# A two-layer graph kernel on eight cores: VectorE makes single masks between the fitting and the parts of the late products

## The chip, the cores and the metric

The kernel runs as one program on the eight cores of one Trainium2 chip, one batch element to each core. Its time is the device time of the slowest core in microseconds (us). Each core has TensorE (PE, with its weight loads shown apart as PEld), VectorE (DVE), ScalarE (ACT), GpSimd (POOL) and SyncE (SP), which issues the transfers. The engines run in order and meet at semaphores.

## What is computed

Layer 0 is chunked masked attention over 2048 nodes with a residual and two layer norms; the change doesn't touch it. Layer 1 is a graph attention layer with four heads of 64 features, cut here to what matters:

```python
Wh = (h @ W).reshape(B, N, 4, 64)
e = s_src[:, :, None, :] + s_dst[:, None, :, :]
e = where(e > 0, e, 0.2 * e)
e = where(adj != 0, e, -inf)
alpha = softmax(e, axis=2)
h_out = einsum('bijh,bjhd->bihd', alpha, Wh)
x = layernorm(x + elu(h_out))
```

The exponential of a leaky sum splits into products of a factor of the row node i and a factor of the column node j: one pair of factors where e > 0 and another where it isn't. So a sum over neighbours is two matrix products with 0/1 patterns: "neighbour and e > 0" (called g in the code) and "neighbour and e <= 0" (called n). The second is also the pattern of all neighbours less the first.

## The kernel before, in words

**Layer 1's passes.** A pass is a head and a stretch of destination nodes (eight groups of 128 nodes, four in the last passes). It goes over 16 tiles jt of 128 source nodes. `SEQ` lists all 144 tiles, and m is a tile's place in it. The first two passes are done half by half: tiles 0 to 7 and 8 to 15 are the first halves of pass 0 and 1, tiles 16 to 23 and 24 to 31 their second halves.

**One tile** is three steps on three engines. `step(m)` on ScalarE (line 1000) makes the pattern e > 0 with 1024 columns. `mask1(m)` on VectorE (line 1341) ands it with the edges and gives g. `sums1(m)` on TensorE multiplies the patterns with the products of source nodes: line 815 with g, line 822 with the rest. Each has 16 matmuls: eight groups of nodes by a high (bf16) and a low (f16) part of the products.

**Wide and narrow tiles.** In a narrow tile VectorE makes n as well by a second instruction (line 1345), and TensorE does 16 matmuls of 65 columns with g and 16 with n. In a wide tile line 1345 is left out: TensorE takes both factor columns with g, 130 columns (line 815), and 65 columns with the plain edges (line 822); the subtraction comes at the end of the pass. `wide(m)` decides: the first six tiles, the tiles in the set `BESIDE`, and the last two passes.

**Buffers.** Steps, g and n have four buffers each: step m waits for mask m-4, and mask m for the sums of tile m-4.

**Products.** They are made in ten pieces r. `product(r, 0)` and `product(r, 1)` (line 1298) multiply node features with the two factors, `products_high(r)` (line 1310) rounds them to bf16, and `products_low(r)` (line 1317) takes the rest. Pieces 0 and 1 are early ones, with a stand-in for the maximum; `fit(p)` (line 1329) corrects pass p's sums in PSUM before its second half. Tile 16 is the first that needs piece 2 and fit(0), tile 24 the first that needs piece 3 and fit(1). `PRODUCT_AT` maps a tile to the piece that starts behind its mask; high comes two tiles later and low three.

**Order.** Every engine's order is written out by hand. VectorE runs mask 12, fit(0), piece 2 with masks 13 and 14 inside it, and then `mask1(m)` and `beside1(m)` for each tile. `beside1(m)` holds whatever goes behind the mask. TensorE runs the products Wh of the last group (line 687), the sums of tiles 10 to 15, a small transpose (line 708), and then all other tiles one after the other. `load_a` on SyncE broadcasts the row factors of a pass; the first of the later ones waits for step 23.

Of the kernel before, what the change touches and what calls it, by code (L numbers as in the profile page):

```python
# [91 lines left out]
def side_jobs():  # L92
# [6 lines left out]
    for g in range(1, NG):  # L99
# [9 lines left out]
        if g + 1 == NG:  # L109
# [30 lines left out]
SEQ = ([(p, jt) for p in range(EARLY) for jt in range(PT)] + [(p, jt) for p in range(EARLY) for jt in range(PT, NT)] +  # L140
       [(p, jt) for p in range(EARLY, len(PASSES)) for jt in range(NT)])
# [5 lines left out]


W_PIECES = [(0, 0, 2), (1, 0, 3), (0, 1, 0), (1, 1, 1), (0, 0, 0), (1, 0, 1), (2, 0, 2), (2, 1, 2), (3, 0, 3), (3, 1, 3)]
PRODUCT_AT = {15: 3, 21: 4, 29: 5, 36: 6, 43: 7, 50: 8, 57: 9}  # L150
W_HIGH_AT = {m + 2: r for m, r in PRODUCT_AT.items()}
W_LOW_AT = {m + 3: r for m, r in PRODUCT_AT.items()}

ELU_AT = {(4, 10): 0, (4, 14): 1, (5, 2): 2, (5, 10): 3, (5, 14): 4, (6, 13): 5, (7, 9): 6, (8, 9): 7}
BESIDE = ({m for m, (_, stages) in SCALE_AT.items() if set(stages) - {2, 3}} | set(PRODUCT_AT) |
          {m + 1 for m in PRODUCT_AT} | set(W_LOW_AT) | {19} |
          {M_AT[at] for at in ELU_AT})


# [15 lines left out]
def build(nc, xT, x, adjT, WqT, WkT, WvT, WoT, bq, bk, bv, bo, gamma, beta, W1, a1, out):  # L175
    with ExitStack() as ctx:
# [890 lines left out]
        def _(dve):  # L1067
# [217 lines left out]
            def product(r, i):  # L1285

                tiles, h, _ = piece_tiles(r)
                if r == 1:
                    dve.wait_ge(s_wh1, NG // 2)
                    dve.wait_ge(s_whc, NG)  # L1290
                    dve.wait_ge(s_xy0, 2)
                if r == 2 and i == 0:
                    dve.wait_ge(s_wh1, NG)
                    dve.wait_ge(s_whc, 2 * NG)
                    dve.wait_ge(s_x1, NG)
                if r >= 4:
                    dve.wait_ge(s_wlo, r - 1)
                nc.vector.tensor_tensor(prod(r)[:, :, i * DV:(i + 1) * DV], wh[:, tiles, h, :],
                                        ((gat_x0, gat_y0) if r < EARLY else (gat_x, gat_y))[i][:, h, tiles].unsqueeze(
                                            2).to_broadcast([P, PT, DV]), ALU.mult).then_inc(s_pr, 1)  # L1300

            def products_high(r):

                tiles, _, place_h = piece_tiles(r)
                dve.wait_ge(s_pr, 2 * r)
                if r == EARLY:
                    dve.wait_ge(s_wh, EARLY)
                if place_h >= H - EARLY:
                    dve.wait_ge(s_o1, EARLY * PT)
                nc.vector.tensor_copy(w_hi[:, place_h, tiles, :], prod(r)).then_inc(s_wh, 1)  # L1310
# [9 lines left out]
            def fit(p):  # L1320

                h = PASSES[p][0]
                dve.wait_ge(s_o1, (p + 1) * PT)
                dve.wait_ge(s_xy, 5)
                for k0, k1, ns in ((0, 2, SLOTS), (2, 3, HT - 2 * SLOTS)):
                    o = ps[:, 3 * p + k0:3 * p + k1, 0:ns * DX].rearrange("p k (s d) -> p k s d", d=DX)
                    for i in range(2):
                        part = o[:, :, :, i * DV:(i + 1) * DV]
                        last = nc.vector.tensor_scalar(part, part, gat_fit[:, i, h:h + 1], None, ALU.mult)
                last.then_inc(s_fit, 1)  # L1330
# [61 lines left out]
            def beside1(m):  # L1392

                p, jt = SEQ[m]
                if m == 19:
                    fit(1)
                if m in SCALE_AT:
                    scale1(*SCALE_AT[m])
                for at, i in ((m, 0), (m - 1, 1)):
                    if at in PRODUCT_AT:  # L1400
                        product(PRODUCT_AT[at], i)
                if m in W_HIGH_AT:
                    products_high(W_HIGH_AT[m])
                if m in W_LOW_AT:
                    products_low(W_LOW_AT[m])
                if (p, jt) in ELU_AT:
                    elu(ELU_AT[p, jt])
                if (p, jt) in ((LAST - 2, 14), (LAST - 2, 15)):

                    i = jt - 14  # L1410
                    dve.wait_ge(s_elu, 6)
                    statistics(ctx1, range(GT * i, GT * i + GT), GT * i)
                if (p, jt) == (LAST - 1, 1):
                    spread(HT)
                if (p, jt) == (LAST, 11):

                    dve.wait_ge(s_elu, LAST)
                    statistics(ctx1, range(2 * GT, 3 * GT))
                if (p, jt) == (LAST, 12):
                    dve.wait_ge(s_ln3, 1)  # L1420
                    spread(GT)
# [71 lines left out]

            mask1(12)
            fit(0)
            product(2, 0)
            product(2, 1)
            products_high(2)
            mask1(13)
            products_low(2)  # L1500
            mask1(14)
            for m in range(15, len(SEQ)):
                mask1(m)
                beside1(m)
            scale1(LAST)
# [39 lines left out]
```

## Time and profile before

| | |
|---|---|
| runs | median of 3: 573.51 us (558.92 to 578.02) |
| profiled execution | 560.01 us; its slowest core spans 558.2 us |
| spans of the eight cores | 548.1 to 558.2 us |
| TensorE busy | 496.6 us (89%) |
| VectorE busy | 474.5 us (85%) |
| ScalarE busy | 437.9 us (78%) |
| GpSimd busy | 289.8 us (52%) |

The span runs from the first to the last instruction of a core. A busy share is the mean over stages with different limits, so it is read by stretches: layer 1's tiles fill roughly the last 180 us.

### The profile page before, as it was taken

The numbers are of one execution on the slowest core, as the hardware profiler recorded it, in microseconds if no ns is written. First come the engines' busy times: TensorE is split into PE (matmuls) and PEld (weight loads), VectorE is DVE, ScalarE is ACT, GpSimd is POOL, SyncE is SP. The second block draws the span as 40 slices with busy tenths as digits, with TensorE's granted clock in tenths as the row PEclk, the third lists the DMA queues.
The fourth block names the chain that finished last, engine by engine and source line by source line (L and its number), as shares of the span: only waits on it lengthen the run. The fifth ranks groups of instructions, "written<-read, shape, count | busy, mean of one in ns | idle before, by whom it ended". The sixth has DMA issues, their size and how long they took to land.

```text
span 558.2 us, 21516 instructions; the slowest of 8 cores (548.1 to 558.2 us)
## 1 busy us (share of the span) xinstructions
PE 496.6 (89%) x9180; PEld 406.0 (73%) x9180; DVE 474.5 (85%) x962; ACT 437.9 (78%) x892; POOL 289.8 (52%) x203
## 2 busy tenths in 40 slices
PE   7997989969978789987989988769999999999991
PEld 4675767746756556865756866458999999999991
DVE  1696879979898998998998999968799998888964
ACT  1485766768778799778899678795699899999793
POOL 0365545667798897899897899875000000000202
PEclk8998989989999999999999999999999999999997
DMA  7543626151122231123331210200002011110013
GB/s 202 155 77 116 132 69 189 41 151 41 40 77 77 77 91 65 53 65 76 79 114 41 77 39 4 76 1 4 2 14 68 9 36 42 41 25 21 4 41 113
DMA packets 28015, 36.93 MB, mean 66 GB/s; under 512 B 2512, under 2 KB 16528, under 8 KB 27920
## 3 DMA queue, kind: packets, MB, share of 16 engines
q1 hardware_dynamic: 26640, 35.04, 22.6%
q8 instruction: 72, 1.18, 0.9%
q10 hardware_dynamic: 1280, 0.53, 0.4%
q14 instruction: 23, 0.19, 0.1%
HBM read 27.13 MB, written 2.13 MB: 52 GB/s over the span
## 4 chain that ended last, share of the span: by engine, by line
PE 47%; DVE 20%; ACT 13%; issue 11%; DMA 5%; SPq 2%; POOL 0%; DVEq 0%; ACTq 0%; POOLq 0%
PE ps L815 14%; PE ps L822 10%; PE ps L763 8%; DVE room L1258 7%; PE ps L744 7%; ACT room L912 5%; ACT ps L946 4%; DMA room<-room 4%; PE ps L687 3%; PE ps L645 3%; DVE room L1283 2%; DVE stats L1152 2%; DVE edge L1087 2%; DMA xt_wh<-xT 1%; SPq L431 1%
## 5 line engine op out<-in xcount | busy, mean ns | idle before, releaser
L525 POOL TENSOR_TENSOR room<-room 128x1024 f16<-128x1024 f32 x112 | 218.8, 1964 | 94.0 <-ACT room L912 85.4
L912 ACT ACTIVATE room<-room,consts 128x1024 f32<-128x1024 f32 x128 | 148.2, 1158 | 67.6 <-DVE room L1258 66.6
L763 PEld LDWEIGHTS ps<-room 128*128 128x128 bf16 (+1 forms) x4096 | 138.8, 99 | 61.2 <-issue 44.1
L763 PE MATMUL ps<-room 128*128 128x65 bf16 (+1 forms) x4096 | 145.8, 195 | 30.4 <-DVE room L1283 26.1
L1258 DVE SCALAR_TENSOR_TENSOR room<-ps,clip_hi 128x1024 f32<-128x1024 f32 x128 | 154.6, 1209 | 11.4 <-PE ps L744 10.7
L1000 ACT ACTIVATE room<-adj_in,b_step 128x1024 fp8e4<-128x1024 f32 (+1 forms) x144 | 139.8, 1042 | 8.4 <-DVE room L1341 8.3
L744 PE MATMUL ps<-room 128*128 128x512 f16 x512 | 133.4, 384 | 8.4 <-DMA room<-room 8.1
L815 PE MATMUL ps<-room 128*128 128x130 bf16 (+3 forms) x2048 | 112.9, 207 | 2.3 <-DVE room L1341 2.1
L946 ACT ACTIVATE ps<-ps,rden 128x64 f32<-128x64 f32 x448 | 100.4, 294 | 5.4 <-DVE rden L1273 4.9
L815 PEld LDWEIGHTS ps<-room 128*128 128x128 fp8e4 x2048 | 95.1, 97 | 3.8 <-DVE room L1341 2.6
L567 POOL TENSOR_SCALAR var<-mv 128x4 f32<-128x4 f32 (+1 forms) x11 | 3.7, 334 | 148.8 <-DVE mv L1158 148.2
L744 PEld LDWEIGHTS ps<-room 128*128 128x128 f16 x512 | 42.0, 99 | 41.3 <-DMA room<-room 9.0
L1341 DVE TENSOR_TENSOR room<-room,edge 128x512 uint16<-128x512 uint16 (+1 forms) x144 | 55.5, 393 | 11.8 <-PE ps L822 5.8
L1283 DVE TENSOR_TENSOR room<-ps,room 128x256 f32<-128x256 f32 x112 | 46.5, 415 | 14.9 <-ACT ps L946 14.3
L1087 DVE TENSOR_SCALAR edge<-adj_in 128x1024 uint8<-128x1024 int32 x32 | 37.3, 1166 | 12.6 <-DMA adj_in<-adjT 12.6
L822 PE MATMUL ps<-room,edge 128*128 128x65 bf16 (+1 forms) x1040 | 44.9, 193 | 0.0
L822 PE MATMUL ps<-room 128*128 128x65 bf16 x1008 | 40.7, 193 | 0.0
L822 PEld LDWEIGHTS ps<-room,edge 128*128 128x128 fp8e4 x1040 | 39.2, 98 | 0.1
L645 PE MATMUL ps<-xt_wh,w_t 128*128 128x256 f32 x128 | 36.4, 409 | 2.9 <-DMA xt_wh<-xT 2.0
L822 PEld LDWEIGHTS ps<-room 128*128 128x128 fp8e4 x1008 | 34.7, 97 | 0.0
L645 PEld LDWEIGHTS ps<-xt_wh,w_t 128*128 128x128 f32 x128 | 25.9, 204 | 11.3 <-issue 3.5
L1273 DVE RECIPROCAL rden<-ps 128x4 f32<-128x4 f32 x128 | 22.1, 173 | 8.0 <-PE ps L763 7.8
(121 smaller groups left out, 483.3 us busy)
## 6 DMA issues: line engine op xcount, KB each, us to landing
adj_in<-adjT SPq DMA_DIRECT2D x32, 512.0 KB, 4.1
room<-room SPq DMA_DIRECT2D x32, 128.0 KB, 2.3
adj_in<-a_scratch SPq DMA_DIRECT2D x8, 512.0 KB, 4.9
xt_wh<-xT SPq DMA_DIRECT2D x4, 512.0 KB, 7.4
xk<-x SPq DMA_DIRECT2D x4, 512.0 KB, 5.1
room<-room SPq DMA_DIRECT2D x28, 64.0 KB, 2.2
out<-x SPq DMA_DIRECT2D x3, 512.0 KB, 3.0
out<-x SPq DMA_DIRECT2D x2, 256.0 KB, 2.3
```

Source lines behind the costliest of these rows:

```text
L525: nc.gpsimd.tensor_tensor(probs_lo[:, k % LOWS, :, :], probs[:, k % PROBS, :, :], probs_hi[:, k % PROBS, :, :], ALU.subtract).then_inc(s_l ...
L645: last = nc.tensor.matmul(o[:, cols], w_t[:, "QK".index(kind), f, p * P:p * P + P], x_t[:, g, f, cols], start=(f == 0), stop=(f == FT - 1))
L744: last = nc.tensor.matmul(ps[:, 2 * (k % 2) + j, :], k16[:, c, h, j * P:j * P + P], q16[:, g % 2, part, h, :], start=(part == 0), stop=(pa ...
L763: last = nc.tensor.matmul(ps[:, 4 + k % 2, t * DV:t * DV + width], p[:, slot, j, t * P:t * P + P], v[:, c, h, j, :], start=(j == 0 and t = ...
L815: nc.tensor.matmul(out_of(t)[:, 0:width], g_bufs[:, m % 4, t * P:t * P + P], w[:, h, jt, 0:width], start=first, stop=False, skip_group_che ...
L822: last = nc.tensor.matmul(out_of(t)[:, DV:DX], rest, w[:, h, jt, DV:DX], start=False, stop=False, skip_group_check=True)
L912: nc.scalar.activation(probs[:, k % PROBS, :, :], probs[:, k % PROBS, :, :], ACT.Exp, scale=0.125, bias=consts[:, 0:1]).then_inc(s_e0, 1)
L946: last = nc.scalar.activation(o if c else ctx0[:, g % 2, t, h * D:h * D + D], o, ACT.Copy, scale=rden[:, k % 4, t:t + 1])
L1000: nc.scalar.activation(step_bufs[:, m % 4, 0:n * P], a_bc[:, i % 2, at:at + n * P], ACT.Relu, scale=STEP, bias=b_step[:, h, jt:jt + 1], sa ...
L1258: nc.vector.scalar_tensor_tensor(out=probs[:, k % PROBS, :, :], in0=ps[:, 2 * (k % 2):2 * (k % 2) + 2, :], scalar=-CLIP, in1=clip_hi[:, (g ...
L1283: nc.vector.tensor_tensor(acc, o, acc, ALU.add).then_inc(s_add, 1)
L1341: nc.vector.tensor_tensor(above, step_bufs[:, m % 4, 0:n * P].bitcast(U16), there, ALU.bitwise_and).then_inc(s_g, 1)
```

## The change

In the code of VectorE masks 13, 14 and 15 stand between fit(0) and the parts of piece 2, one at a time; the loop over the rest starts at tile 16. The set `BESIDE` gets tiles 11 to 16, so that these are wide. Piece 3 starts at tile 17 in place of 15, piece 4 at 22 in place of 21, and fit(1) is at tile 21 in place of 19.

```diff
-PRODUCT_AT = {15: 3, 21: 4, 29: 5, 36: 6, 43: 7, 50: 8, 57: 9}
+PRODUCT_AT = {17: 3, 22: 4, 29: 5, 36: 6, 43: 7, 50: 8, 57: 9}
 W_HIGH_AT = {m + 2: r for m, r in PRODUCT_AT.items()}
 W_LOW_AT = {m + 3: r for m, r in PRODUCT_AT.items()}
...
 BESIDE = ({m for m, (_, stages) in SCALE_AT.items() if set(stages) - {2, 3}} | set(PRODUCT_AT) |
-          {m + 1 for m in PRODUCT_AT} | set(W_LOW_AT) | {19} |
+          {m + 1 for m in PRODUCT_AT} | set(W_LOW_AT) | set(range(11, 17)) | {21} |
           {M_AT[at] for at in ELU_AT})
...
-                if m == 19:
+                if m == 21:
                     fit(1)
...
             mask1(12)
             fit(0)
+            mask1(13)
             product(2, 0)
+            mask1(14)
             product(2, 1)
+            mask1(15)
             products_high(2)
-            mask1(13)
             products_low(2)
-            mask1(14)
-            for m in range(15, len(SEQ)):
+            for m in range(16, len(SEQ)):
                 mask1(m)
                 beside1(m)
```

Among tiles 10 to 25 the wide ones were 15, 16, 18, 19, 21, 22 and 24. They are now 11 to 18, 20 to 23 and 25: thirteen in place of seven. No other tile changes.

VectorE from mask 12 to mask 15, in the order before (a L1341 is a mask, a L1345 the second instruction of a narrow tile):

```order
L1341 TENSOR_TENSOR room<-room,edge 128x512
L1345 TENSOR_TENSOR room<-room,edge 128x512
L1329 TENSOR_SCALAR ps<-ps,gat_fit 128x2x3x65 x2
L1329 TENSOR_SCALAR ps<-ps,gat_fit 128x2x65 x2
L1298 TENSOR_TENSOR xk<-xt_wh,gat_x 128x8x65
L1298 TENSOR_TENSOR xk<-xt_wh,gat_y 128x8x65
L1310 CAST room<-xk 128x1040
L1341 TENSOR_TENSOR room<-room,edge 128x512
L1345 TENSOR_TENSOR room<-room,edge 128x512
L1317 TENSOR_TENSOR room<-xk,room 128x1040
L1341 TENSOR_TENSOR room<-room,edge 128x512
L1345 TENSOR_TENSOR room<-room,edge 128x512
```

The same place in the order now, from mask 12 to masks 16 and 17:

```order
L1341 TENSOR_TENSOR room<-room,edge 128x512
L1329 TENSOR_SCALAR ps<-ps,gat_fit 128x2x3x65 x2
L1329 TENSOR_SCALAR ps<-ps,gat_fit 128x2x65 x2
L1341 TENSOR_TENSOR room<-room,edge 128x512
L1298 TENSOR_TENSOR xk<-xt_wh,gat_x 128x8x65
L1341 TENSOR_TENSOR room<-room,edge 128x512
L1298 TENSOR_TENSOR xk<-xt_wh,gat_y 128x8x65
L1341 TENSOR_TENSOR room<-room,edge 128x512
L1310 CAST room<-xk 128x1040
L1317 TENSOR_TENSOR room<-xk,room 128x1040
L1341 TENSOR_TENSOR room<-room,edge 128x512 x2
```

Masks 13 to 15 moved ahead of the cast of piece 2, and the second instructions of tiles 12 to 14 are gone.

TensorE in the changed kernel from the last Wh products (L687) on, tiles 10, 11 and 12, with the row's number, as the rows read alike:

```order
4345 L687 MATMUL ps<-w1,w_t 128x256 x8
4346 L815 MATMUL ps<-room 128x65 x16
4347 L822 MATMUL ps<-room 128x65 x16
4348 L815 MATMUL ps<-room 128x130 x16
4349 L822 MATMUL ps<-room,edge 128x65 x16
4350 L815 MATMUL ps<-room 128x130 x16
4351 L822 MATMUL ps<-room,edge 128x65 x16
```

Before, rows 4348 to 4355 (tiles 11 to 14) were like 4346 and 4347. The number of matmuls stays. In a widened tile 16 of the 32 have 130 columns in place of 65. ScalarE's and SyncE's orders are the same as before.

## Rows read from the trace of the kernel before

**Rows 1.** Cores: span, mean granted TensorE clock.

```profile
core 2: 558.2 us, clock 0.979
core 4: 557.6 us, clock 0.988
core 7: 557.9 us, clock 0.980
```

**Rows 2.** Windows of core 2: stretch, length, busy us by engine, clock.

```profile
core 2: us, PE busy (x) PEld busy (x) DVE busy (x) ACT busy (x) POOL busy (x), PEclk, DMA share, GB/s
403.70:409.60 5.90, 4.84 (x133) 4.42 (x132) 5.39 (x12) 5.08 (x6) 0.00 (x0) 1.00 0.01 3
409.60:424.00 14.40, 14.40 (x371) 14.31 (x372) 14.23 (x31) 13.76 (x15) 0.00 (x0) 1.00 0.15 39
424.00:460.00 36.00, 36.00 (x954) 36.00 (x951) 34.63 (x82) 32.85 (x32) 0.00 (x0) 1.00 0.14 33
460.00:500.00 40.00, 40.00 (x1135) 40.00 (x1133) 35.59 (x86) 39.43 (x41) 0.00 (x0) 1.00 0.10 30
```

**Rows 3.** Timeline of core 2's TensorE: start, us, work, idle before and releaser.

```profile
404.32 0.64 PE L815 MATMUL ps<-room 128*128 128x65 bf16 x16
...
406.25 0.65 PE L815 MATMUL ps<-room 128*128 128x65 bf16 x16
406.74 0.65 PE L822 MATMUL ps<-room 128*128 128x65 bf16 x16
407.64 0.66 PE L815 MATMUL ps<-room 128*128 128x65 bf16 x16 [0.25 <-DVE room L1341]
...
409.59 0.65 PE L815 MATMUL ps<-room 128*128 128x65 bf16 x16 [0.81 <-DVE room L1341]
...
410.56 1.07 PE L815 MATMUL ps<-room 128*128 128x130 bf16 x16
411.46 0.66 PE L822 MATMUL ps<-room,edge 128*128 128x65 bf16 x16
411.96 0.27 PE L708 MATMUL ps<-ident,a_group 128*16 128x128 f32 x1
412.07 1.07 PE L815 MATMUL ps<-room 128*128 128x130 bf16 x16
...
421.93 1.07 PE L815 MATMUL ps<-room 128*128 128x130 bf16 x16
```

**Rows 4.** Timeline of core 2's VectorE.

```profile
402.32 0.42 DVE L1341 TENSOR_TENSOR room<-room,edge 128x512 uint16<-128x512 uint16 x1
...
403.12 1.68 DVE L1329 TENSOR_SCALAR ps<-ps,gat_fit 128x390 f32<-128x390 f32 x4
405.20 0.70 DVE L1298 TENSOR_TENSOR xk<-xt_wh,gat_x 128x520 f32<-128x520 f32 x1 [0.41 <-issue]
405.82 0.69 DVE L1298 TENSOR_TENSOR xk<-xt_wh,gat_y 128x520 f32<-128x520 f32 x1
406.55 0.70 DVE L1310 CAST room<-xk 128x1040 bf16<-128x1040 f32 x1
407.17 0.42 DVE L1341 TENSOR_TENSOR room<-room,edge 128x512 uint16<-128x512 uint16 x1
...
407.96 1.23 DVE L1317 TENSOR_TENSOR room<-xk,room 128x1040 f16<-128x1040 f32 x1
409.12 0.42 DVE L1341 TENSOR_TENSOR room<-room,edge 128x512 uint16<-128x512 uint16 x1
```

**Rows 5.** Timeline of core 2's ScalarE: the last copy of Wh, then steps 13 onwards.

```profile
404.52 0.60 ACT L889 ACTIVATE xt_wh<-ps 128x512 f32<-128x512 f32 x1 [1.13 <-PE ps L687]
405.01 9.45 ACT L1000 ACTIVATE room<-adj_in,b_step 128x1024 fp8e4<-128x1024 f32 x9
```

**Rows 6.** The page's costliest groups: busy, mean ns of one, idle before.

```profile
L815 PEld LDWEIGHTS ps<-room 128*128 128x128 fp8e4 x2048 | 95.1, 97 | 3.8 <-DVE room L1341 2.6
```

**Rows 7.** Timeline of core 2's VectorE, late in layer 1.

```profile
515.00 0.42 DVE L1341 TENSOR_TENSOR room<-room,edge 128x512 uint16<-128x512 uint16 x1 [0.51 <-PE ps L822]
```

**Rows 8.** Timeline of core 4's TensorE around tile 24.

```profile
420.78 0.40 PE L822 MATMUL ps<-room,edge 128*128 128x65 bf16 x8 [2.48 <-issue]
421.01 0.64 PE L815 MATMUL ps<-room 128*128 128x65 bf16 x16
421.50 0.99 PE L822 MATMUL ps<-room 128*128 128x65 bf16 x16
...
425.41 0.66 PE L822 MATMUL ps<-room,edge 128*128 128x65 bf16 x16
```

## The prediction, made before the changed kernel was run

> **What bounds the kernel now.** I read the cores first, because the time is that of the slowest: cores 2, 7 and 4 lie within 0.6 us of each other [rows 1], so whatever happens must happen on all of them, and what one core alone gains is worth nothing. Next come the windows of core 2 around the edit [rows 2]. The reader is to see two things. In 403.7 to 409.6, where VectorE fits and makes piece 2, TensorE is busy 4.84 of 5.90 us. From 409.6 on it is busy 14.40 of 14.40, 36.00 of 36.00 and 40.00 of 40.00 us, at a granted clock of 1.00, which is 2.4 GHz. VectorE has a slack of 1.4 us in 424 to 460 and of 4.4 in 460 to 500. So there is one short place where VectorE ends the wait, and behind it a long one where only matmul time counts.
>
> The timeline of TensorE gives the size of the short place [rows 3]. Tile 12 starts at 406.25, and a narrow tile takes 0.97 us (0.49 from its first to its second row, 0.48 for the second), so tile 13 could start at 407.22. It starts at 407.64: 0.42 lost. Tile 14 could then start at 408.61 and starts at 409.59: 0.98 lost. Together **1.40 us**, counted from start to start; the two bracketed idle times (0.25 and 0.81) are smaller as they begin at the modelled end of a matmul. Both have masks as releasers, and the timeline of VectorE shows why [rows 4]: mask 13 starts at 407.17 behind the cast, mask 14 at 409.12 behind the low part.
>
> **The change part by part.**
>
> *Tiles 11 to 14 made wide.* A wide tile goes from 410.56 to 411.96, or by the next engine row 1.39 to 1.40 us; its first half takes 0.90 and its second 0.49 [rows 3]. Against 0.97 that is 0.42 more. Four tiles: **+1.68 us** of TensorE, all of it on the path, since TensorE has work from 404.32 on, tile after tile.
>
> Half a tile is 16 matmuls: 0.49/16 is 30 ns for 65 columns and 0.90/16 is 57 ns for 130 [rows 3]. A weight load lasts 97 ns on average, longer than either spacing [rows 6], and yet the narrow form is twice as fast, so the loads overlap and don't set the pace. The Trainium skill (TensorE: Matmul & The Clock Gate, section "Back-to-back issue gap") says that in a stream of weight loads and matmuls the spacing is set by both, about 81 ns at 128 columns. By that rule a 65-column matmul could be held by its weight load as much as one of 130, widening would be free, and the sum would lose its two positive terms.
>
> *Masks 13, 14 and 15 moved forward.* TensorE will ask for them later than before, as tiles 11 and 12 are longer: tile 10 at 404.32, tile 11 at 405.29, 12 at 406.68, 13 at 408.07, 14 at 409.46, 15 at 410.85, and the transpose at 412.24. Now what VectorE can deliver. Fit(0) starts behind a single mask 12, so by 402.8 at the latest and ends by 404.4 [rows 4]. Mask 13 then waits for step 13. ScalarE starts it at 405.01 and needs 9.45/9 = 1.05 us for each [rows 5], and it can't start earlier, being behind the copy of Wh that TensorE releases. So step 13 is there at 406.06, 14 at 407.11, 15 at 408.16. Queued behind mask 13 is the first product of piece 2, which the wait holds from 405.20 to about 406.4. With 0.34 us for a mask, 0.62 for a product, 0.62 for the cast (all start to start, as 405.20 to 405.82 and 406.55 to 407.17 [rows 4]; a mask's bound is 0.42) the list is: mask 13 to 406.4, product to 407.05, mask 14 to 407.45, product to 408.1, mask 15 to 408.5, cast to 409.2, low part (1.16 from 407.96 to 409.12) to 410.3. Masks 13, 14 and 15 are 1.6, 2.0 and 2.3 us ahead of TensorE. Tile 16 needs the low part of piece 2 at 412.35: 2.0 us to spare. Both idle times go: **-1.40 us**. Late next is nothing on VectorE, it is TensorE itself. If the cover went, each 0.1 us beyond 2.0 costs 0.1.
>
> *Other tiles in the new set.* Tiles 17, 20, 23 and 25 become wide and 19 and 24 narrow: a net two. **+0.84 us**, on the path, since TensorE has no idle there [rows 2].
>
> *Six second instructions less on VectorE* (about 0.4 us each, 2.6 in all). Two are ahead of fit(0), where VectorE then waits for step 13; four lie where it keeps up with TensorE anyway. Worth nothing. Without this relief VectorE would still have its 2.0 us.
>
> *Piece 3, piece 4 and fit(1) later.* Piece 3 now has its low part behind mask 20, fit(1) is behind mask 21. Following VectorE on from 410.3 with the same durations, and holding each mask until the tile four earlier is done, I get the low part by about 415.7 and the fit's end by 417.7. Tile 24 needs both at 421.93 + 1.12 = 423.05 [rows 3]: over 5 us to spare. Zero. Piece 4 is needed at tile 32 only and is in work from tile 22. ScalarE and SyncE issue the same instructions in the same order; the first later broadcast hangs on step 23, which ScalarE reaches at its own pace. Zero.
>
> *What comes back later.* A delay could be swallowed at the end, if VectorE led there. It waits 0.51 us for TensorE at 515.00 [rows 7], so it is tied to TensorE and the delay passes through to the end.
>
> **Sum:** 1.68 - 1.40 + 0.84 = **+1.12 us**, on the profiled execution's 560.01: **561.1 us**. That execution is near the lowest of the runs shown (558.92) and 13.5 us below their median of 573.51. The sum is made for such an execution. Against the median the same 1.12 us would give 574.6.
>
> **The rivals.**
>
> *A: TensorE stalls for its own instructions on the slowest core.* Core 4 stands 2.48 us in the middle of tile 24, put down to no releaser, and behind it runs at 1.2 GHz for a while: from 421.01 to 425.41 it does two and a half tiles in 4.40 us [rows 8] (two narrow and the wide half at full clock: 2 x 0.97 + 0.90 = 2.84; so +1.56). Core 2 shows next to nothing there. The program of TensorE is as long as before, so the same spot remains, but it is reached 1.1 us later against a broadcast that starts as before. For it: spots where chance decides have moved. Against it: later means more time for the code. If it fell on core 2 or 7: 561.1 + 2.48 + 1.56 = **565.2**, slower than before by 0.9%. It decides where the stall passes about 2 us, the one after which rows show the lower clock. It would take more than two of them to pass 2%.
>
> *B: The idle time stays.* If mask 13 or 14 came more than 1.6 or 2.0 us later than worked out, or the low part over 2.0 us later, TensorE would wait as before and carry the wide tiles too: 560.01 + 2.52 = **562.5**. For it: the new wait for step 13 heads VectorE's queue. Against it: the 1.05 us cadence of steps is the most regular number in the trace. This is also the case in which the change doesn't do what it says.
>
> *C: Widening costs nothing.* 560.01 - 1.40 = **558.6**. For it: only that weight loads last longer than a matmul. Against it: 57 against 30 ns in the same stretch. It is the time that the rule of "Back-to-back issue gap" would give.
>
> *D: TensorE's clock falls through the stretch.* To end 11.2 us (2%) above, 10.1 beyond the sum's 1.1, it would need some 20 us at 1.2 GHz, a loss six times that of core 4. The windows show 1.00 from 403.7 to 500 [rows 2], with 90.4 us of TensorE busy without a break; that 1.4 us of rest less would change this, nothing in these rows suggests.
>
> **How the numbers follow.** Forecast 0.74; A 0.11; B 0.07; C 0.04; D, or the like in the other direction, 0.04. The predicted time is that of the forecast. Its own range, with the bounds of the terms (a mask at 0.42, start to start errors of 0.1 on each of six tiles) and 0.3% between executions, is 558.8 to 563.4. But the three runs of the same kernel reach from 558.92 to 578.02, and the changed one is timed by the same kind of runs, so the range reaches up to 578.02 + 1.1 = 579; at the lower end case C, less a few tenths, gives 558.3. A measurement of this kernel can't tell less than about 2% from no change, 11.2 us. Every case but D stays within: faster 0.02, same 0.95, slower 0.03.
>
> **What would show it.** Right: in the changed kernel's timeline TensorE goes from tile 10 to tile 25 with no wait for a mask; tiles 11 to 14 take 1.39 us each; tile 16 starts some 0.3 us later behind the Wh products than before (8.0 us after tile 10 in place of 7.75); tile 26 starts 1.1 later. VectorE shows a wait of some 1.5 us for ScalarE ahead of mask 13. Wrong: a wait of TensorE at tile 16 or 24 with line 1317 or 1329 as releaser (B); a stall put down to issue near tile 24 on the slowest core and a clock under 1.00 behind it (A); 16 matmuls of 130 columns in 0.49 us (C). The total would be wrong without any step being wrong if layer 0, which is untouched, ran some us longer or shorter on the slowest core.

## The result: 1.7% slower in this measurement, with stalls on four cores of eight

The changed kernel has a median of 572.25 us (565.8 to 586.91, four runs), the kernel before, beside it on the same chip, 567.09 us (558.92 to 578.02, four runs). The ratio is 1.017 with a 95% interval of 1.0117 to 1.0222. It rests on two runs of each kernel, 565.8 and 572.11 against 558.92 and 560.66. The 572.11 is not a clean one: in some executions, whatever the kernel, the cores of a die run at a lower granted clock and take some per cent longer, and there the slowest cores, 7 and 6, stood at 0.939 and 0.935; by 565.8 alone the ratio is 1.011. The profiled execution took 565.80 us, 5.8 more than the profiled one before. The forecast was +1.1 us. So the time is inside the range (558.3 to 579.0), and the likeliest case missed: by this interval there is a slowdown, and of more than +1.1 us, though its size rests on few runs.

Cores of the changed kernel: span, mean granted clock of TensorE.

```profile
core 1: 557.7 us, clock 0.985
core 2: 560.4 us, clock 0.990
core 3: 564.0 us, clock 0.980
core 5: 552.3 us, clock 0.984
core 6: 561.8 us, clock 0.981
```

Before, core 3 was not among the slow ones; cores 2, 7 and 4 were [rows 1]. The span of a core splits at the last Wh products (line 687), which begin layer 1's tiles; I call their start T. What lies ahead of T is untouched by the change and differs by 10 us and more among cores and executions. What lies behind T, in us, by core 0 to 7:

| | behind T |
|---|---|
| before | 157.4 to 159.1 on seven cores, 161.8 on core 4 (the stall of [rows 8]) |
| changed | 159.0, 158.6, 166.7, 170.6, 158.9, 158.6, 164.2, 160.4 |

Two groups are to be seen. Four cores of the changed kernel need 158.6 to 159.0, which is the best time before plus 1.2 to 1.6. The other four need 1.4 to 11.6 us more than that. The mean of the eight went from 158.6 to 162.1, up 3.5 us where the sum had 1.1. Core 3 reached T at 393.4, 7.4 us ahead of core 2 before (404.32 less the 3.5 us of those products), and still ended 5.8 us later.

The timeline of core 3's TensorE shows first what the forecast said and then what it didn't. The columns are start, length, instruction, count, and in brackets the idle time before and its releaser.

```profile
396.99 0.64 PE L815 MATMUL ps<-room 128*128 128x65 bf16 x16
...
397.95 1.07 PE L815 MATMUL ps<-room 128*128 128x130 bf16 x16
...
403.52 1.07 PE L815 MATMUL ps<-room 128*128 128x130 bf16 x16
...
405.03 1.07 PE L815 MATMUL ps<-room 128*128 128x130 bf16 x16
...
416.22 0.41 PE L822 MATMUL ps<-room 128*128 128x65 bf16 x8
419.05 0.40 PE L822 MATMUL ps<-room 128*128 128x65 bf16 x8 [2.42 <-issue]
...
427.44 0.40 PE L822 MATMUL ps<-room,edge 128*128 128x65 bf16 x8 [3.09 <-issue]
...
455.61 0.73 PE L822 MATMUL ps<-room 128*128 128x65 bf16 x10 [2.46 <-issue]
```

Tile 10 starts at 396.99 and tile 16 at 405.03, 8.04 us later, without a wait: tiles 11 to 15 take 1.39 us each. Both idle times of [rows 3] are gone, and VectorE waits 2.31 us for ScalarE ahead of mask 13, where I had said some 1.5. But in the middle of tile 24, in the middle of tile 28 and once more some 28 us on, the engine stands for 2.42, 3.09 and 2.46 us with nothing named as releaser. The windows of the same core give the cost of that:

```profile
core 3: us, PE busy (x) PEld busy (x) DVE busy (x) ACT busy (x) POOL busy (x), PEclk, DMA share, GB/s
396.80:416.60 19.80, 19.80 (x475) 19.61 (x474) 17.45 (x35) 19.41 (x21) 0.00 (x0) 1.00 0.21 28
416.60:431.70 15.10, 9.59 (x190) 9.46 (x189) 7.79 (x18) 7.87 (x8) 0.00 (x0) 0.89 0.30 39
431.70:455.00 23.30, 21.45 (x582) 21.33 (x579) 20.28 (x46) 19.37 (x18) 0.00 (x0) 1.00 0.13 26
455.00:460.00 5.00, 4.39 (x78) 4.39 (x79) 3.36 (x7) 2.30 (x2) 0.00 (x0) 0.66 0.02 3
460.00:500.00 40.00, 40.00 (x1119) 40.00 (x1117) 34.45 (x83) 37.84 (x38) 0.00 (x0) 1.00 0.17 30
```

TensorE is full up to 416.6 and from 460 on, as before [rows 2]. Between them it is busy 9.59 of 15.10 us in one window, and behind the second and the third stall the granted clock falls to 1.2 GHz for a while (the means 0.89 and 0.66). The three stalls are 7.97 us, and core 3 is 12.1 us above a core without stalls (158.5); most of the rest goes with the two stretches at the lower clock.

What does TensorE wait for? The transfers of core 3 in four windows say it: 410.3 to 416.6, 416.6 to 418.7, 418.7 to 425.0 and 425.0 to 427.0. The columns are packets, MB, share of the 16 DMA engines; q1 is SyncE's queue, q8 and q14 bring instructions.

```profile
q1 hardware_dynamic: 266, 0.52, 63.1%
...
q8 instruction: 1, 0.02, 2.8%
q1 hardware_dynamic: 6, 0.00, 0.6%
...
q1 hardware_dynamic: 268, 0.52, 68.6%
q14 instruction: 1, 0.01, 1.1%
...
q8 instruction: 1, 0.02, 2.9%
q1 hardware_dynamic: 4, 0.00, 0.3%
```

In the first and the third window SyncE's broadcast of a pass's row factors (512 KB) is under way, 6.3 and 6.4 us long, and TensorE's queue q8 brings nothing. Its packet comes as the broadcast ends, at 416.67 and at 425.08, and TensorE goes on 2.4 us behind each, at 419.05 and 427.44. The profile's page has the same in a median: the broadcast's line went from 4.9 us from issue to landing (core 2 before) to 7.6 (core 3 now).

```profile
adj_in<-a_scratch SPq DMA_DIRECT2D x8, 512.0 KB, 7.6
...
L822 PE MATMUL ps<-room,edge 128*128 128x65 bf16 x1136 | 49.4, 194 | 3.1 <-issue 3.1
```

In the profile's page q8 has 72 packets and 1.18 MB, so 16 KB in each. The Trainium skill (Runtime: NRT & Kernel Launch, section "Instruction fetch mechanics") says that instructions are refilled in blocks of 16 KiB, which are 256 of them. The trace agrees: a tile is 32 matmuls with 32 weight loads, so a block is four tiles, and the stalls stand mid-tile 24 and mid-tile 28. The same section of the Trainium skill says that crossing a block costs little and is mostly hidden. The trace disagrees: on core 3 it cost 2.42 to 3.09 us three times.

The third stall is like them: the third broadcast ends 60.0 us behind T, and TensorE goes on at 62.2.

Such stalls are not new. In the kernel before, five of the eight cores stand in the middle of tile 24, for 0.39, 0.55, 0.55, 1.35 and 2.48 us, and none at tile 28. In the changed one four stand at tile 24 (1.15 to 2.68 us), and three of them again at tile 28.

The theory is then: a block of TensorE's code that is asked for while a broadcast is in flight comes behind it. The rivals are that the stalls come from the later masks or from the wide tiles themselves.

### The profile page after: what moved, and what is told of

Same layout as the page of the kernel before. It is cut to its first block, busy times and chain, and to the rows that moved or that the text cites. A ratio compares the mean times of both kernels' runs of the same rounds, so it can differ in the third digit from the quotient of the medians.

```text
span 564.0 us, 21510 instructions; the slowest of 8 cores (550.6 to 564.0 us)
## 1 busy us (share of the span) xinstructions
PE 499.0 (88%) x9180; PEld 409.9 (73%) x9180; DVE 470.7 (83%) x956; ACT 439.2 (78%) x892; POOL 289.3 (51%) x203
## 3 DMA queue, kind: packets, MB, share of 16 engines
q8 instruction: 72, 1.18, 0.9%
## 4 chain that ended last, share of the span: by engine, by line
PE 49%; DVE 19%; ACT 14%; issue 12%; DMA 4%; SPq 1%; POOL 0%; DVEq 0%; ACTq 0%; POOLq 0%
PE ps L815 15%; PE ps L822 10%; PE ps L763 8%; DVE room L1258 7%; PE ps L744 6%; ACT room L912 5%; ACT ps L946 4%; PE ps L645 4%; PE ps L687 3%; DMA room<-room 3%; DVE room L1283 2%; DVE stats L1152 2%; DVE edge L1087 2%; DMA xt_wh<-xT 1%; ACT x L919 1%
## 5 line engine op out<-in xcount | busy, mean ns | idle before, releaser
L763 PE MATMUL ps<-room 128*128 128x65 bf16 (+1 forms) x4096 | 144.9, 194 | 30.4 <-DVE room L1283 26.1
L1258 DVE SCALAR_TENSOR_TENSOR room<-ps,clip_hi 128x1024 f32<-128x1024 f32 x128 | 154.5, 1208 | 11.6 <-PE ps L744 10.9
L815 PE MATMUL ps<-room 128*128 128x130 bf16 (+3 forms) x2048 | 117.5, 210 | 1.3 <-DVE room L1341 1.1
L815 PEld LDWEIGHTS ps<-room 128*128 128x128 fp8e4 x2048 | 99.3, 98 | 2.5 <-DVE room L1341 1.3
L567 POOL TENSOR_SCALAR var<-mv 128x4 f32<-128x4 f32 (+1 forms) x11 | 3.5, 315 | 162.1 <-DVE mv L1158 161.5
L1341 DVE TENSOR_TENSOR room<-room,edge 128x512 uint16<-128x512 uint16 (+1 forms) x144 | 55.5, 394 | 26.7 <-PE ps L822 17.9
L822 PE MATMUL ps<-room,edge 128*128 128x65 bf16 x1136 | 49.4, 194 | 3.1 <-issue 3.1
L822 PEld LDWEIGHTS ps<-room,edge 128*128 128x128 fp8e4 x1136 | 43.3, 98 | 3.2 <-issue 3.2
L822 PE MATMUL ps<-room 128*128 128x65 bf16 (+1 forms) x912 | 38.0, 195 | 5.2 <-issue 5.2
L1087 DVE TENSOR_SCALAR edge<-adj_in 128x1024 uint8<-128x1024 int32 x32 | 34.9, 1089 | 8.8 <-DMA adj_in<-adjT 8.8
L645 PE MATMUL ps<-xt_wh,w_t 128*128 128x256 f32 x128 | 35.0, 397 | 3.0 <-DMA xt_wh<-xT 2.0
L822 PEld LDWEIGHTS ps<-room 128*128 128x128 fp8e4 x912 | 32.2, 98 | 5.5 <-issue 5.5
```

Source lines behind the costliest of these rows:

```text
L645: last = nc.tensor.matmul(o[:, cols], w_t[:, "QK".index(kind), f, p * P:p * P + P], x_t[:, g, f, cols], start=(f == 0), stop=(f == FT - 1))
L763: last = nc.tensor.matmul(ps[:, 4 + k % 2, t * DV:t * DV + width], p[:, slot, j, t * P:t * P + P], v[:, c, h, j, :], start=(j == 0 and t = ...
L815: nc.tensor.matmul(out_of(t)[:, 0:width], g_bufs[:, m % 4, t * P:t * P + P], w[:, h, jt, 0:width], start=first, stop=False, skip_group_che ...
L822: last = nc.tensor.matmul(out_of(t)[:, DV:DX], rest, w[:, h, jt, DV:DX], start=False, stop=False, skip_group_check=True)
L1258: nc.vector.scalar_tensor_tensor(out=probs[:, k % PROBS, :, :], in0=ps[:, 2 * (k % 2):2 * (k % 2) + 2, :], scalar=-CLIP, in1=clip_hi[:, (g ...
L1341: nc.vector.tensor_tensor(above, step_bufs[:, m % 4, 0:n * P].bitcast(U16), there, ALU.bitwise_and).then_inc(s_g, 1)
```

## The experiments

Besides the ratio I give the time behind T of the eight cores in the profiled execution, and the mean span of a core over all runs (cores of a die with a clock below 0.97 left out), with its standard error behind a ±. It scatters less than the time of the slowest. The runs of one table, and those of the first four experiments, share a chip and their runs of the kernel before. The cores of one execution aren't independent, so a ± here is rather too small.

### Both kernels without the later broadcasts

The broadcasts for pass 2 on are left out (ScalarE goes on with the row factors of passes 0 and 1, so the values differ, the work doesn't).

```diff
-            for i in range(EARLY, LOADS):
-                load_a(i)
...
-                if jt == 0:
+                if jt == 0 and i < EARLY:
```

In the kernel before:

> The kernel before, with SyncE's seven later broadcasts of row factors left out (only the first two are made, so passes 2 on compute with old row factors). Theory F (TensorE's own instructions wait in the transfer queues behind a broadcast, and it stands when they come late): no idle time put down to issue near tiles 24, 28 and 50, no clock under 1.00 between 400 and 540 us, from the start of the last Wh products to the end 157.4 us on every core (the least that cores of the kernel before showed); the time 1 to 4 us below before. Theory N (the stalls have another cause, and fall where chance puts them): stalls of 0.3 to 3 us stay at the same places on some cores, the time within 1 us of before.

In the changed one:

> The changed kernel, with the same seven broadcasts left out. Theory F: no stall either, and 158.5 us from the last Wh products to the end on every core, 1.1 us above the same stretch of the kernel before without them; so the whole of what the changed kernel lost beyond 1.1 us is stalls behind broadcasts. Theory N: stalls stay. A third theory (the change costs more than 1.1 us in itself, by wide tiles later on): 3 us or more above the kernel before without broadcasts, on every core.

Measured: 157.3 to 157.8 us behind T on all eight cores in the kernel before, 158.4 to 158.6 on all eight in the changed one, and no stall in the tiles of any core. The ratios to the kernel before are 0.9986 (0.994 to 1.0032) and 0.996 (0.9915 to 1.0005); a core takes 551.2 ± 0.4 and 552.4 ± 0.3 us where the kernel before takes 552.8 ± 0.25. So the broadcasts make the stalls, and what is left between the two behind T is the change's own: 1.0 us. The two ratios stand in the other order, so they are too coarse to show it. The timelines of core 2 show it in place. T, and tile 26, of the kernel before without broadcasts (its lines stand two higher, 813 for 815):

```profile
392.57 3.70 PE L685 MATMUL ps<-w,w_t 128*128 128x256 f32 x16
...
399.43 0.66 PE L813 MATMUL ps<-room 128*128 128x65 bf16 x16 [0.25 <-DVE room L1339]
...
401.37 0.65 PE L813 MATMUL ps<-room 128*128 128x65 bf16 x16 [0.81 <-DVE room L1339]
...
416.07 0.64 PE L813 MATMUL ps<-room 128*128 128x65 bf16 x16
```

The same places in the changed kernel without broadcasts:

```profile
392.46 3.70 PE L685 MATMUL ps<-w,w_t 128*128 128x256 f32 x16
...
417.10 0.64 PE L813 MATMUL ps<-room 128*128 128x65 bf16 x16
```

Tile 26 starts 23.50 us behind T in the one and 24.64 in the other: 1.14 us, where the sum said 1.12.

### The changed kernel with its broadcasts moved or cut

The second and all further broadcasts six steps later, the first where it was:

```diff
-                    sp.wait_ge(s_st, M_AT[i - 2, NT - 1] + 1)
+                    sp.wait_ge(s_st, M_AT[i - 2, NT - 1] + 1 + (6 if i > 2 else 0))
```

> The changed kernel, where the broadcasts from the second of the later ones on are issued six steps of ScalarE later (about 6 to 7 us). Theory F: the first stall, at tile 24, stays on cores whose first broadcast lasts over 4 us; the second, at tile 28, is gone on every core, since the request that follows the first stall finds the queues empty. Slowest cores gain 2 to 5 us against the changed kernel, time 1 to 3 us above before. Theory N: stalls at tile 28 as often as before (three cores of eight had one of 1.8 to 3.1 us).

Each in quarters of 128 KB, one step apart, so that a block of code can go between:

```diff
+                for k in range(4):
+                    sp.wait_ge(s_st, M_AT[i - 2, NT - 1] + 1 + k)
+                    g, part = divmod(k, 2)
...
-                    act.wait_ge(s_abc[i % 2], DMA * (i // 2 + 1))
+                    act.wait_ge(s_abc[i % 2], 4 * DMA * (i // 2 + 1))
```

> The changed kernel, where each broadcast is issued as four transfers of a quarter each, each behind one more step of ScalarE. Theory F: an instruction transfer waits at most for one quarter (about 1 us), so there is no stall over 0.5 us at tile 24 or 28 on any core, 158.5 us from the last Wh products to the end, and the time lies 1 to 4 us below before: under both kernels. Theory N: stalls as in the changed kernel.

Measured, later: 158.4 to 159.3 behind T, stalls of 0.24 to 0.72 us only (one at tile 24, the others some 39 us behind T), ratio 0.9997 (0.9948 to 1.0045). In quarters: 158.4 to 158.5 on all eight cores, no stall, ratio 1.0033 (0.9975 to 1.0091). Where broadcasts aren't in the way of the code, the changed kernel needs 158.5. The wide tiles and the masks are as in the changed kernel, and the stalls are gone: both rivals fall. It is the runs without broadcasts and in quarters that say so. In the later one the first broadcast is where it was, and I had expected its stall at tile 24 to stay; it lasted only 3.4 to 4.1 us on all eight cores of that execution, so the later one can't tell its shift from luck.

### The changed kernel again, and its two parts apart

The same kernel, more runs, on another chip:

> The changed kernel once more, with more runs than the two undisturbed ones that the result rests on. Theory F1 (the change makes stalls more likely and longer: the second later broadcast begins 0.85 us earlier against the work, before the request that follows the first stall): stalls at tile 28 on one to three cores, the mean span of cores 555 to 557 us against 552.8 before, ratio 1.005 to 1.015. Theory F2 (the stalls are the same in both kernels, and the first measurement caught bad ones): mean span of cores 553.9 us, 1.1 above before, ratio 1.000 to 1.004.

The new order of masks and products, with the wide tiles as before:

```diff
+    if 10 <= m <= 25:
+        return m in {15, 16, 18, 19, 21, 22, 24}
```

> The changed order of VectorE (masks 13 to 15 between the fitting and the parts of piece 2, piece 3 at tile 17, piece 4 at 22, fit(1) at 21), with wide and narrow tiles as before. TensorE: idle at tiles 13 and 14 gone (1.40 us), a new idle of 0.1 at tile 15 and 0.6 at tile 16, as mask 16 stands behind the low part of piece 2 and no wide tile covers it: 0.7 us less than before from the last Wh products to the end. F1 with the order as its cause: the second later broadcast begins earlier, by 25.3 us after the Wh products. F1 with the lighter masks as its cause: it begins at 26.1 as before.

The kernel before with the new wide tiles:

```diff
+    if 10 <= m <= 25:
+        return 11 <= m <= 18 or 20 <= m <= 23 or m == 25
```

> The order as before, with the changed kernel's wide tiles (11 to 18, 20 to 23, 25). TensorE reaches tile 13 at 0.84 us later and tile 14 at 1.3 us later, and VectorE, without the second instructions, has mask 13 0.4 us and mask 14 0.1 us earlier, so both idle times are covered by wide tiles alone: 1.1 us more than before on undisturbed cores, the same as the changed kernel. Then the new places of the masks are worth nothing. If they are worth something, an idle of 0.2 us or more stands at tile 14. Second later broadcast at 25.3 us after the Wh products if lighter masks make it early, at 26.1 if not.

And the kernel before with its broadcasts six steps later:

> The kernel before, with the broadcasts from the second of the later ones on issued six steps of ScalarE later. Theory F: cores lose only the first stall (0.3 to 2.5 us where the first broadcast is long); no stall at tile 28 in either form, mean span of cores 552 to 553 us, at or up to 0.5 us under before and about 1.1 us under the changed kernel with late broadcasts (552.9). Theory N: no difference to before.

| | time, ratio to before | mean core (before 553.9 ± 0.4) | behind T |
|---|---|---|---|
| changed, again | 564.86; 1.0019 (0.9982 to 1.0057) | 555.5 ± 0.5 | 158.7 to 160.0 on six cores, 165.1, 165.4 |
| order alone | 570.96; none | 554.6 ± 0.6 | 157.6 to 158.8 |
| wide alone | 569.75; 1.0038 (0.9956 to 1.0121) | 555.6 ± 0.7 | 158.7 to 160.1 on six cores, 179.8, 180.8 |
| before, later | 569.76; 0.9983 (0.9902 to 1.0064) | 553.9 ± 0.5 | 157.2 to 159.6 |

The 1.7% did not come again: the changed kernel is 0.2% above the one before, which is the sum's +1.1 us, with room for 0.4% more (the ratio rests on 9 runs against 11). The mechanism did come again. Core 2's TensorE:

```profile
418.26 0.40 PE L822 MATMUL ps<-room 128*128 128x65 bf16 x8 [1.50 <-issue]
...
426.65 0.60 PE L822 MATMUL ps<-room,edge 128*128 128x65 bf16 x8 [3.09 <-issue]
```

They are tiles 24 and 28 once more, and this core needs 165.4 us behind T, 6.7 more than the best of that execution.

Order alone tells that the 1.40 us came from the wrong cause. TensorE of its core 7 (line 817 is 815, 1343 is 1341), tiles 15 and 16:

```profile
403.44 1.08 PE L817 MATMUL ps<-room 128*128 128x130 bf16 x16 [0.17 <-DVE room L1343]
...
405.86 1.07 PE L817 MATMUL ps<-room 128*128 128x130 bf16 x16 [0.74 <-DVE room L1343]
```

The waits at tiles 13 and 14 are gone, and 0.17 and 0.74 us of new ones stand at 15 and 16; tile 16 starts only 0.16 us earlier behind T than before (11.12 for 11.28). I had expected 0.7. Wide alone, core 3, tiles 11 and 14 and the transpose behind tile 15:

```profile
399.56 1.07 PE L817 MATMUL ps<-room 128*128 128x130 bf16 x16
...
403.73 1.07 PE L817 MATMUL ps<-room 128*128 128x130 bf16 x16
406.52 0.27 PE L710 MATMUL ps<-ident,a_group 128*16 128x128 f32 x1
```

There is no wait either: the tiles follow 1.39 us apart. Four wide tiles last 1.68 us longer, and in that time the masks arrive by themselves. Tile 16 starts 11.57 us behind T and tile 26 24.64 us, to the hundredth as in the changed kernel. So behind the wide tiles the move of the masks is worth nothing that shows; without them it brings tile 16 forward by 0.16 us.

The 180 us of wide alone are stalls as well. This is its core 0 (line 824 is 822), granted the full clock behind T but for stretches behind stalls and at the end:

```profile
419.10 0.40 PE L824 MATMUL ps<-room 128*128 128x65 bf16 x8 [1.41 <-issue]
427.76 0.40 PE L824 MATMUL ps<-room,edge 128*128 128x65 bf16 x8 [3.36 <-issue]
456.49 0.73 PE L824 MATMUL ps<-room 128*128 128x65 bf16 x10 [3.01 <-issue]
480.60 0.52 PE L824 MATMUL ps<-room 128*128 128x65 bf16 x12 [2.34 <-issue]
501.30 0.57 PE L824 MATMUL ps<-room 128*128 128x65 f16 x13 [2.97 <-issue]
522.32 0.61 PE L824 MATMUL ps<-room 128*128 128x65 f16 x15 [2.88 <-issue]
```

Core 1 has six too, and each of the two needs 21 us or more above the best of that execution; cores 2 and 3 of the same die need 158.7 to 159.9. So the worst stalls on record came without the new order of the masks.

The trace of the transfers gives the part that I had called zero. The first later broadcast starts 17.0 us behind T in all these kernels, at the earliest cores. The second starts at 26.1 in the kernel before, at 25.3 in the changed one and in wide alone, at 26.9 in order alone: ScalarE reaches step 31 0.8 us earlier with the wide tiles in, while TensorE reaches tile 28 1.1 us later.

### Quarters, and a broadcast one step later

The kernel before in quarters, order alone in quarters, the changed kernel with the second and further broadcasts one step later, and the changed one in quarters again:

> The kernel before, each later broadcast in four transfers, each behind one more step of ScalarE. Theory F: no stall over 0.2 us, 157.4 us from the last Wh products to the end on every core, 1.1 under the changed kernel with the same transfers (158.4 to 158.5 on all eight); mean span of undisturbed cores 1 to 2 us under before. Theory N: no difference to before.

> The changed order with the wide tiles of before, and the later broadcasts in four transfers. Best order found so far: tile 16 starts 0.16 us earlier than before, so 157.2 to 157.6 us from the last Wh products to the end on every core, no stall over 0.3 us, time as for the kernel before with split transfers within 0.3 us. If the order alone were worth the 1.40 us of idle that it takes away at tiles 13 and 14, it would be 156.0.

> The changed kernel, with the broadcasts from the second of the later ones on issued one step of ScalarE later, so that the second begins 26.1 to 26.9 us after the last Wh products as in the kernel before, not 25.3. Theory F1 (its early start is what adds the stall at tile 28): stalls at tile 24 as in the changed kernel (0.7 to 2.7 us on two to five cores), none at tile 28, no second and third stall, mean span of cores about 554. If the second stall hangs on the length of the broadcasts alone: stalls of 1.5 to 3 us at tile 28 on two or three cores.

> The changed kernel with split transfers, timed beside the kernel before with split transfers: 158.4 to 158.5 us from the last Wh products to the end on every core, 1.1 us above the other; the ratio of the two times 1.002. If the changed kernel were worse or better in itself than 1.1 us, it would show here, where no stall blurs it.

| | time, ratio to before | mean core (before 554.5 ± 0.4) | behind T |
|---|---|---|---|
| before, quarters | 559.88; 1.0 (0.9957 to 1.0043) | 552.5 ± 0.4 | 157.2 to 157.9, one 158.9 |
| order alone, quarters | 561.82; 1.0055 (0.9998 to 1.0111) | 553.4 ± 0.4 | 157.5 to 157.8, one 158.8 |
| changed, one step later | 573.9; 1.0153 (1.009 to 1.0215) | 557.6 ± 0.8 | 159.6 to 163.1 |
| changed, quarters | 561.32; 1.001 (0.9967 to 1.0054) | 553.1 ± 0.4 | 158.4 to 158.8, one 159.5 |

In quarters all three kernels have lost the stalls at tiles 24 and 28 (one core in each has a later one, 0.49 to 0.97 us), and the changed one is again 1.1 us above the one before behind T. No one of them is a kernel that beats the one before by its slowest core: the kernel before in quarters has a mean core 2.0 us lower, and a ratio of 1.000.

Order alone in quarters, at 157.5 and more behind T, is not below the kernel before in quarters, at 157.2 and more. Core 5 of it in quarters shows where its 0.16 us goes (line 821 is 815, 1347 is 1341; T is 407.96):

```profile
430.33 0.65 PE L821 MATMUL ps<-room 128*128 128x65 bf16 x16
...
431.62 0.65 PE L821 MATMUL ps<-room 128*128 128x65 bf16 x16 [0.17 <-DVE room L1347]
```

The second row is tile 26, which waits for its mask and starts 23.66 us behind T, against 23.50 in the kernel before in quarters.

One step later is the run that teaches most. No core stalls at tile 24 or 28; at tile 24 that isn't the shift's doing, as the first broadcast is where it was and lasted 3.4 to 4.2 us on all cores. And yet the mean core is 3.1 us above that of the kernel before, with the ratio of two runs at 1.0153, for this (core 0's TensorE):

```profile
455.19 0.48 PE L822 MATMUL ps<-room 128*128 128x65 bf16 x10 [0.89 <-issue]
...
474.50 0.53 PE L822 MATMUL ps<-room 128*128 128x65 bf16 x12 [0.33 <-issue]
...
493.28 0.57 PE L822 MATMUL ps<-room 128*128 128x65 f16 x13 [1.05 <-issue]
...
512.99 0.61 PE L822 MATMUL ps<-room 128*128 128x65 f16 x15 [1.57 <-issue]
```

A stall in pass after pass, some 19 us apart: four on each of four cores, one to four shorter ones in the main on the others; behind T that makes 1.1 to 4.6 us above 158.5. A pass is 16 tiles, which is four blocks of code, and one broadcast. The two keep their distance from pass to pass, so a shift by one step that puts a broadcast on a request can do so every time.

### A transfer more, to force the second stall

Between the first and the second broadcast SyncE fetches 256 KB that nobody reads, so that the second ends later:

```diff
+                if i == EARLY:
+                    sp.dma_start(spare[:, :], a_dram[0, 0, :].partition_broadcast(P)).then_inc(s_spare, DMA)
```

> The kernel before with one more transfer (2 KB to each of 128 partitions, to a buffer that nothing reads) right behind the first later broadcast, so that the queues are busy for about 5.3 in place of 3.5 us, to 22.3 us after the last Wh products. Both theories: a first stall at tile 24 of 2 to 2.7 us on every core. F1 (early second broadcast): the second begins at 26.1 us or later, behind the request that comes 3.4 us after the late one (25.7): no stall at tile 28, 160 to 162 us from the Wh products to the end. F2 (long queues alone make it): a stall of 1.5 us or more at tile 28 on most cores.

> The changed kernel with the same transfer. First stall at tile 24 of 1 to 1.7 us on every core (TensorE is there 1.1 us later). F1: the second broadcast begins at 25.3 us, ahead of the request at 25.7, so a stall of 2 to 3 us at tile 28 and the lower clock behind it on most cores, 164 to 168 us from the Wh products to the end, 3 us or more above e13. F2: as many stalls at tile 28 as in e13, and 1 us or less between the two.

> The changed order of VectorE with the wide tiles of before, and the same transfer. Its second later broadcast begins at 26.9 us. F1: first stall as in e13, none at tile 28, 160 to 162 us. If the order of the masks were the cause of the second stall: as e14.

> The order before with the changed kernel's wide tiles, and the same transfer. Its second later broadcast begins at 25.3 us. F1, with the wide tiles (VectorE's left out second instructions) as its cause: as e14, stalls of 2 to 3 us at tile 28 on most cores, 164 to 168 us. If the order were the cause: as e13.

| with the transfer | time, ratio to before | mean core (before 553.9 ± 0.5) | behind T | stall at tile 28 |
|---|---|---|---|---|
| before | 571.31; 1.0117 (0.9899 to 1.0335) | 558.0 ± 1.0 | 159.4 to 164.4 | 1 of 8 cores (1.32) |
| changed | 579.54; none | 558.6 ± 1.3 | 159.5 to 170.6 on six cores, 178.4, 178.8 | 3 of 8 (1.45 to 1.55) |
| order alone | 566.28; 1.0019 (0.9936 to 1.0101) | 555.0 ± 0.6 | 158.0 to 159.7 on six, 163.7, 166.6 | 1 of 8 (1.4) |
| wide alone | 574.36; 1.0211 (1.0025 to 1.0397) | 558.5 ± 1.4 | 160.0 to 166.6 | 2 of 8 (1.17, 0.35) |

More traffic ahead of a request makes the kernel slower, which the theory says; the forecast that it would do so at tile 28 on most cores of the kernels with wide tiles, and not on the others, missed. The fetch delayed the first request instead: tile 24 stood up to 4.44 us in the kernel before and up to 5.76 in wide alone, and on several cores of all but the kernel before the two broadcasts ran into one. A second broadcast that waits for ScalarE is late where the first stall was long, so the two stalls aren't independent, and this test couldn't part them. Order alone bore it best, 1.1 us on the mean core, where the others lost 4.1 to 4.8; its second broadcast is the latest of the four. (The mean core of wide alone is of eight cores only, and the 178.4 and 178.8 us are not stalls in the main: these two cores of the changed kernel ran at a granted clock of 0.81 from ahead of T to 134 us behind it.)

## Why the prediction was right and wrong

**Tiles 11 to 14, +1.68, and two more wide, +0.84: right.** The wide tiles take 1.39 us, and tile 26 comes 1.14 us later in the pair without broadcasts, +1.12 in the sum. This also ends case C: widening cost 0.42 us a tile. The Trainium skill (TensorE: Matmul & The Clock Gate, section "Back-to-back issue gap") says that weight loads and matmuls both set the spacing, about 81 ns at 128 columns. The trace disagrees, at 57 ns a matmul of 130 columns and 30 ns of 65.

**The idle time, -1.40: the right amount from the wrong cause.** It goes because the wide tiles give VectorE time, not because the masks are moved. With the moves alone 0.16 us is gained at tile 16, and lost again by tile 26. In the text this hid a link between two terms: widening four tiles costs 1.68 less the 1.40 that it fills.

**"Zero" for the later pieces, ScalarE and SyncE: this step failed.** The sum holds no term for what the broadcasts do to TensorE's code, and the profiled execution has 12.1 us of it on its slowest core and 3.6 on the mean of eight (162.1 less 158.5), against 1.2 in the kernel before (158.6 less 157.4). I wrote that the first later broadcast hangs on step 23, which ScalarE reaches at its own pace, and stopped at the first. It does start at 17.0 us behind T as before. The second starts 0.8 us earlier, and I had not followed what then meets it. Whether these 0.8 us are what added the stalls is not shown (see below).

**Rival A: right in kind, too cheap and too unlikely.** I priced one stall, 2.48 and 1.56 us, on one core. The slowest core had three, 7.97 us, with two stretches at 1.2 GHz, 12.1 us behind T together. I had looked at core 4's stall only, where five cores of the kernel before had one at tile 24. The price of the lower clock was about right: +1.56 us, and 1.60 behind the 3.09 us stall (4.38 us for two wide tiles in place of 2.78). The chance of 0.11 rested on "later means more time for the code". That took the broadcast for a fixed one and the stall for a single event; but the code comes in blocks of four tiles, so each has its own race, and a stall keeps the phase of the next. I also said that it would decide only from over 2 us on the slowest core. But four of eight cores stalled, and a core that stands 12 us needs no late start to be the slowest.

**What stays open.** Whether the changed kernel stalls more often than the one before. A stall at tile 28 was seen on 7 of the 24 cores profiled in kernels with wide tiles (3 and 2 in the two profiles of the changed one, 2 in wide alone, the two cores with six stalls) and on none of 16 in the kernel before and order alone, and the second broadcast is 0.8 us earlier just there. Against it: cores of one execution aren't independent, the ratio of the second measurement is 1.0019, not 1.017, and the forced stalls didn't sort the kernels. The mean core is 1.6 us above (555.5 ± 0.5 against 553.9 ± 0.4), 1.1 of which the sum explains. That the first measurement's slowdown is stalls is shown by its trace for one execution, the 565.8; the 572.11 has two cores at a lower clock in it. That the change causes 1.7% is not shown. Why a broadcast takes 3.6 us on one core and 6.4 on another was not tried. The request for a block isn't in the trace: that it was made during the broadcast is inferred, from packets of q8 that otherwise followed one another by as little as 3.4 us.

## What to carry to other kernels

A stall put down to issue in the middle of an instruction group is a question about transfers: look which queue is busy before it and whether the engine's own instruction packet comes as that queue falls silent. When an edit shifts one engine against another, follow every large transfer behind it, not the first alone, and count whether transfers and code blocks have the same period, since then a collision comes back in each pass. Before an idle time is credited to a reordering, ask whether the other half of the edit fills it already.

## What the runs showed of the hardware

- TensorE's instructions came in packets of 16 KB, four tiles' worth. During each of the first two later broadcasts of 512 KB (two profiles, 16 cores) one such packet came: in 30 of 32 cases in the last 1.1 us or at the end, and twice 1.7 and 2.8 us before it. Without the extra transfer TensorE went on 2.2 to 2.6 us behind the packet's start. Stalls were 0.2 to 3.4 us, and 5.76 with the extra transfer.
- The same 512 KB took 3.6 us on one core and 6.4 on another of the same execution. Cut in quarters one step apart it caused no stall at tile 24 or 28 in any of four profiles (32 cores).
- Behind stalls TensorE was often granted 1.2 GHz for some us: in the changed kernel's profile behind core 6's 2.27 us and core 3's 3.09 and 2.46, but not behind core 3's 2.42; in wide alone behind 2.07 us on core 1, but not behind 2.97 on core 0. In the changed kernel's profile, behind the 3.09 us stall on core 3 two wide tiles took 4.38 us in place of 2.78.
